# Twelve GpSimd operations of 1536 columns issued as forty-eight of 384, in a two-layer graph network on eight Trainium2 cores

## Chip, cores and metric

One Trainium2 (trn2) chip, all eight cores. The 128 graphs are split sixteen to a core, and every core runs the same program on its own graphs; nothing passes between cores. The metric is the device time of the slowest core in microseconds (us), the median of several runs.

## The reference

Everything is float32; a graph has 128 nodes of 384 features. The model is two residual blocks, `x = x + L0(relu(layernorm(x)))` and then `x = x + L1(relu(layernorm(x)))`.

L0 is a stack of two attention layers. For each layer:

```python
m_left, m_right = h @ W_left.T, h @ W_right.T
u_left, u_right = h @ m_left.T / temper, h @ m_right.T / temper
u = u_left on and above the diagonal, u_right below it (masks made from adj)
e = exp(u) * adj
attention = e / (e.sum(2) + 1e-10)
ctx = attention @ (h @ W_lin.T + b_lin)
h = relu((ctx - mean) / (std + 1e-3) * a + b)        # std with H - 1; a and b are rows of 384
```

L1 is one layer: scores `h @ h.T`, a softmax masked by the adjacency, values from three weight matrices (left of the diagonal, the diagonal itself, right of it), a sum over the neighbours, and

```python
o = relu((ctx - mean) / sqrt(var + 1e-12) * gamma + beta)   # gamma and beta are rows of 384
```

The change touches only the multiplications by `a` and `gamma` and the additions of `b` and `beta`.

## The kernel before

**Tiling.** A core holds its sixteen graphs as four groups of four (`G = 4`). The activations of a group are one tile of 128 partitions (the nodes) by 4 x 384 columns. Matmuls are done in split precision: each float32 operand is a high part (written by ScalarE) plus a low part (written by VectorE or GpSimd), and each product takes three matmuls (lines 352 to 354 and 1218 to 1220). There are no framework queues: each engine has its own instruction stream, written out by hand, and they meet at semaphores.

**L0 phase** (`l0_phase`). TensorE follows the list `order`, in which the work of layer A (first attention layer) of group t and of layer B (second) of group t - 1 alternate. GpSimd makes the masks (lines 880, 881), the small inverses (lines 888 to 901), the low halves of the values (line 907) and sums and masks the scores (lines 915, 920). When layer B of a group is done, `centre` on VectorE (line 613) subtracts the mean and divides, and GpSimd's `times_a` (line 928) and `plus_b` (line 934) multiply and add the affine rows over the whole tile `c[B]`; VectorE's `residual` (line 698) adds the result to `x`. This is so for groups 0 and 1, in iterations t = 2 and t = 3. In iteration 3, `centre(2, 4)` and `centre(A, 3)`, eight operations of line 613, stand in a row on VectorE beside `plus_b`, and TensorE's next `turn` waits for the second of them.

**L1 phase** (`l1_phase`). It begins once all engines are through L0. Groups 2 and 3 of L0 are finished inside it: group 2 by `before_times_a` and `before_plus_b` (lines 1620, 1626) in the first microseconds, group 3 by `tail_times_a` (line 1673, iteration 0) and `tail_plus_b` (line 1679, iteration 1). The end of L1 for a group is `times_gamma` (line 1139) and `plus_beta` (line 1145), run as whole tiles in iterations 1 and 2 and, for the last two groups, in other code that already works graph by graph (`before_affine`, lines 1726 and 1728; `last_add`, line 1733), which the change leaves alone.

In each of the four iterations TensorE does the scores (line 1230), turns their cross part (1242), makes twelve values in four PSUM banks, LEFT 0 to 3, RIGHT 0 to 3, SELF 0 to 3 (1218 to 1220), transposes the next group (1267) and multiplies by the attention (1218 to 1220 again). A bank is free for a new value only when VectorE's `value_out` (line 1388) has emptied it, so TensorE runs at most four values ahead of VectorE. VectorE's stream of iteration t is: moments of the last context (1374, 1380), LEFT 0, sum of scores (1420, 1422), LEFT 1, `masked` (1428, 1429), LEFT 2 and 3, moments of the next group (1374, 1380), RIGHT 0 to 3, `residual` (1448), `context_low` (1442), in iteration 0 the moments of L0's last group and line 1478, SELF 0 to 3 with the diagonal (1434), the low half of the transposed group (1487), and the contexts (1397) with line 1499. The last iteration is ordered differently (`last_iteration`).

GpSimd's stream of iteration t is: `end_inverse` (lines 1650 to 1654, 1631 to 1635), the low halves of LEFT 0 to 3 (line 1685), `front_inverse` (1640, 1631 to 1635), the low halves of RIGHT 0 to 3, `masks` of the next group (1692), and then the affine operations of that iteration. `front_inverse` is what ScalarE's `centre(FRONT)` (line 1301) needs, and TensorE's transposes (1267) need that. At the start of the phase GpSimd does `before_times_a`, `masks(0)`, `before_plus_b`, and only then iteration 0.

**Who waits for the changed operations.** Each of the twelve has one `wait_ge` ahead of it and one `then_inc` on it. None of their results is used soon: `residual` and lines 1478, 1512 on VectorE read them.

Of the kernel before, what the change touches and what calls it, by code (L numbers as in the profile page):

```python
# [29 lines left out]
ALU = mybir.AluOpType  # L30
ACT = mybir.ActivationFunctionType

P = 128
CORES = 8
G = 4
A, B = 0, 1
# [15 lines left out]
def l0_phase(nc, kept, x, adj, adj_t, w_left, w_right, w_lin_t, b_lin, ln_cols, ln_a1, ln_b1, l1_consts, l1_weights, adj_diag, x2):  # L52
    n_graphs, S, H = x.shape
# [9 lines left out]
    with ExitStack() as ctx:  # L63
# [3 lines left out]
        def sem(name):  # L67
            return kept["stack"].enter_context(nc.semaphore("l0_" + name))
# [10 lines left out]
        a1, b1 = kept["a1"], kept["b1"]  # L79
# [27 lines left out]
        c = kept["c"]  # L107
# [38 lines left out]
        end_centred, end_scaled, end_shifted, x2_ready = sem("end_centred"), sem("end_scaled"), sem("end_shifted"), sem("x2_ready")  # L146
# [716 lines left out]
        def _(pool):  # L863
# [58 lines left out]
            def times_a(g):  # L922

                pool.wait_ge(end_centred, g + 1)
                if g == 0:

                    pool.wait_ge(affine_loaded, 3 * 16)
                pool.tensor_tensor(c[B][:, :, 0:H], c[B][:, :, 0:H], a1[:, None, :].to_broadcast([P, G, H]),
                                   ALU.mult).then_inc(end_scaled, 1)

            def plus_b(g):

                pool.wait_ge(end_scaled, g + 1)
                pool.tensor_tensor(c[B][:, :, 0:H], c[B][:, :, 0:H], b1[:, None, :].to_broadcast([P, G, H]),
                                   ALU.add).then_inc(end_shifted, 1)

            for i in range(G):
                front_inverse(0, slice(i, i + 1), i + 1)
# [7 lines left out]
            for t in range(1, groups):  # L946
# [15 lines left out]
                if t == LAST:  # L962
                    times_a(t - 2)
                    sigma_inverse(A, t)
                    plus_b(t - 2)
                    values_low(B, t - 1, (0,))
                    sum_scores(B, t - 1)
                    values_low(B, t - 1, (1,))
                    mask_exp(B, t - 1)
                    values_low(B, t - 1, (2, 3))  # L970
                else:
                    if t >= 2:
                        times_a(t - 2)
                        plus_b(t - 2)
                    sum_scores(B, t - 1)
                    values_low(B, t - 1, (0,))
                    mask_exp(B, t - 1)
                    values_low(B, t - 1, (1, 2, 3))
                    sigma_inverse(A, t)
# [5 lines left out]
def l1_phase(nc, kept, x, x2, adj_t, out):  # L985
    n_graphs, S, H = x2.shape
# [10 lines left out]
    with ExitStack() as ctx:  # L997
        def sb(name, shape, dt=F32):
            return ctx.enter_context(nc.sbuf_tensor("l1_" + name, shape, dt))

        def sem(name):
            return kept["stack"].enter_context(nc.semaphore("l1_" + name))
# [8 lines left out]
        bias, gam, bet = kept["l1_consts"]  # L1011
        adj_diag = kept["adj_diag"]

        tail_x, tail_c, a1, b1 = kept["xres"], kept["c"][A], kept["a1"], kept["b1"]
        tail_rsum = sb("tail_rsum", [P, 2, G])

        before_c, before_mv, before_inv = kept["c"][B], kept["mv"], kept["inv"]
# [23 lines left out]
        c = [sb(f"c{i}", [P, G, HV]) for i in (0, 1)]  # L1041
# [29 lines left out]
        scaled, shifted, out_ready = sem("scaled"), sem("shifted"), sem("out_ready")  # L1071

        before_step = sem("before_step")
        tail_rsum_step, tail_divided, tail_centred = sem("tail_rsum_step"), sem("tail_divided"), sem("tail_centred")
        tail_step, tail_ready = sem("tail_step"), sem("tail_ready")
# [59 lines left out]
        def times_gamma(engine, done):  # L1135

            engine.wait_ge(z_ready[END], done)
            z = zc[(done - 1) % 2]
            engine.tensor_tensor(z[:], z[:], gam[:, None, :].to_broadcast([P, G, H]), ALU.mult).then_inc(scaled, 1)

        def plus_beta(engine, done):

            engine.wait_ge(scaled, done)
            z = zc[(done - 1) % 2]
            engine.tensor_tensor(z[:], z[:], bet[:, None, :].to_broadcast([P, G, H]), ALU.add).then_inc(shifted, 1)

# [461 lines left out]
        def _(pool):  # L1610
# [6 lines left out]
            def before_times_a():  # L1617

                pool.wait_ge(before_step, 3)
                pool.tensor_tensor(before_c[:, :, 0:H], before_c[:, :, 0:H], a1[:, None, :].to_broadcast([P, G, H]),  # L1620
                                   ALU.mult).then_inc(before_step, 1)

            def before_plus_b():

                pool.wait_ge(before_step, 4)
                pool.tensor_tensor(before_c[:, :, 0:H], before_c[:, :, 0:H], b1[:, None, :].to_broadcast([P, G, H]),
                                   ALU.add).then_inc(before_step, 1)

            def inverse(n, step0):

# [39 lines left out]
            def tail_times_a():  # L1670

                pool.wait_ge(tail_centred, 1)
                pool.tensor_tensor(tail_c[:, :, 0:H], tail_c[:, :, 0:H], a1[:, None, :].to_broadcast([P, G, H]),
                                   ALU.mult).then_inc(tail_step, 1)

            def tail_plus_b():

                pool.wait_ge(tail_step, 1)
                pool.tensor_tensor(tail_c[:, :, 0:H], tail_c[:, :, 0:H], b1[:, None, :].to_broadcast([P, G, H]),
                                   ALU.add).then_inc(tail_step, 1)  # L1680

            def value_low(w, i, t):

# [12 lines left out]
            def iteration(t):  # L1696
                table = jobs(t)
                if t >= 1:
                    end_inverse(t - 1)
                for i in range(G):  # L1700
                    value_low(LEFT, i, t)
                front_inverse(t)
                for i in range(G):
                    value_low(RIGHT, i, t)

                pool.wait_ge(et_masked, t + 1)
                masks(t + 1)
                if t == 0:
                    tail_inverse()
                    tail_times_a()  # L1710
                if t == 1:
                    tail_plus_b()
                if t >= 1:
                    times_gamma(pool, t)
                    plus_beta(pool, t)
# [49 lines left out]

            before_bias()
            before_times_a()

            pool.wait_ge(consts_set, 1)
            masks(0)  # L1770
            before_plus_b()
            for t in range(groups - 1):
                iteration(t)
# [81 lines left out]
```

## Times and profile before

| | us |
|---|---|
| median of 3 runs | 358.35 (358.04 to 358.64) |
| the profiled execution's own time | 357.1 |
| its span, slowest core (core 5) | 355.4 |
| spans of the eight cores | 353.6 to 355.4 |
| granted TensorE clock, eight cores | 0.971 to 0.986 |

| engine | busy us | share of the span | instructions |
|---|---|---|---|
| TensorE matmul | 330.3 | 93% | 1893 |
| VectorE | 270.6 | 76% | 572 |
| ScalarE | 169.1 | 48% | 329 |
| GpSimd | 209.3 | 59% | 216 |

In the rows, PE is TensorE, DVE is VectorE, ACT is ScalarE, POOL is GpSimd and SP the engine that issues the DMAs. A time is counted from the start of the span. The duration of an instruction includes time in which it has been issued and stands blocked: an operation that takes 0.69 us in one row and 3.62 us in another, with equal shapes, did equal work.

### The profile page before, as it was taken

How to read it: one execution, taken by the hardware profiler on the slowest of the kernel's cores; microseconds unless marked ns; L12 is line 12 of the kernel's file. 1: busy time of each engine (PE TensorE's matmuls, PEld its weight loads, DVE VectorE, ACT ScalarE, POOL GpSimd, SP SyncE). 2: the span in 40 equal slices, each digit the busy share in tenths (PEclk: the TensorE clock that was granted, in tenths of full speed). 3: DMA queues.
4: the chain of work that ended last, by engine and by line, in shares of the span. 5: the costliest groups of instructions: out<-in, count | busy, mean ns of one | idle time of the engine just before them, and what ended most of it. 6: DMA issues, size and time to landing. Idle time of an engine off the chain costs nothing. (4 is left out here: it accounts for less than half of the span.)

```text
span 355.4 us, 5235 instructions; the slowest of 8 cores (353.6 to 355.4 us)
## 1 busy us (share of the span) xinstructions
PE 330.3 (93%) x1893; PEld 306.2 (86%) x1893; DVE 270.6 (76%) x572; ACT 169.1 (48%) x329; POOL 209.3 (59%) x216
## 2 busy tenths in 40 slices
PE   7998999999999999999998999798999999995870
PEld 7787889889889889889888889797999999995860
DVE  4776775747566697647769778849999889999997
ACT  2535463635438445347462694474507607606220
POOL 4132553502830992805975615367948998977984
PEclk9999999999999999999999999998999999999985
DMA  7893270020670000266000570040164000430213
GB/s 175 231 204 116 71 226 3 9 50 3 112 147 2 1 0 2 88 172 185 8 1 2 175 187 10 0 130 19 45 176 165 24 8 1 150 119 0 90 66 112
DMA packets 26570, 29.19 MB, mean 82 GB/s; under 512 B 1328, under 2 KB 26288, under 8 KB 26544
## 3 DMA queue, kind: packets, MB, share of 16 engines
q1 hardware_dynamic: 26400, 28.65, 29.1%
q8 instruction: 15, 0.25, 0.3%
q10 hardware_dynamic: 144, 0.20, 0.2%
q14 instruction: 11, 0.09, 0.1%
HBM read 23.34 MB, written 5.51 MB: 81 GB/s over the span
## 5 line engine op out<-in xcount | busy, mean ns | idle before, releaser
L907 POOL TENSOR_TENSOR val_lo<-val,val_hi 128x384 fp32r<-128x384 f32 x31 | 31.3, 1015 | 41.1 <-ACT val_hi L465 40.6
L636 DVE TENSOR_TENSOR pt_lo<-pp,pt_hi 128x512 fp32r<-128x512 f32 x48 | 32.5, 684 | 29.4 <-ACT pt_hi L458 29.4
L458 ACT CAST pt_hi<-pp 128x512 fp32r<-128x512 f32 x48 | 28.2, 587 | 52.2 <-PE pp L354 52.2
L1218 PE MATMUL l_pq<-kept_w_hi,ht_split 128*128 128x384 f32 x144 | 49.7, 345 | 2.4 <-DVE l_val L1388 2.4
L1219 PE MATMUL l_pq<-kept_w_lo,ht_split 128*128 128x384 f32 x144 | 49.2, 341 | 0.0
L1220 PE MATMUL l_pq<-kept_w_hi,ht_split 128*128 128x384 f32 x144 | 49.0, 341 | 0.0
L1685 POOL TENSOR_TENSOR l_val_lo<-l_val,l_val_hi 128x384 fp32r<-128x384 f32 x32 | 32.4, 1037 | 5.1 <-ACT l_val_hi L1295 5.1
L880 POOL TENSOR_TENSOR m_right<-adj_n,after 128x512 f32<-128x512 f32 x8 | 10.9, 1359 | 36.1 <-DMA adj_n<-in_adj 36.1
L465 ACT CAST val_hi<-val 128x384 fp32r<-128x384 f32 x32 | 16.1, 514 | 32.7 <-DVE val L649 32.5
L1218 PEld LDWEIGHTS l_pq<-kept_w_hi,ht_split 128*128 128x128 f32 x144 | 27.5, 191 | 3.1 <-DVE l_val L1388 3.1
L1219 PEld LDWEIGHTS l_pq<-kept_w_lo,ht_split 128*128 128x128 f32 x144 | 27.7, 192 | 0.0
L1220 PEld LDWEIGHTS l_pq<-kept_w_hi,ht_split 128*128 128x128 f32 x144 | 27.6, 192 | 0.0
L915 POOL TENSOR_TENSOR eu<-um 128x512 f32<-128x512 f32 x7 | 10.0, 1432 | 27.5 <-DVE um L661 27.5
L649 DVE TENSOR_TENSOR val<-pq,bias 128x384 f32<-128x384 f32 x32 | 17.1, 550 | 7.7 <-PE pq L354 7.7
L1295 ACT CAST l_val_hi<-l_val 128x384 fp32r<-128x384 f32 x32 | 14.8, 508 | 13.8 <-DVE l_val L1388 13.8
L352 PE MATMUL pp<-ht_hi_a,kept_w_hi 128*128 128x512 f32 x54 | 21.3, 394 | 0.0
L354 PE MATMUL pp<-ht_hi_a,kept_w_lo 128*128 128x512 f32 x54 | 21.3, 394 | 0.0
L353 PE MATMUL pp<-ht_lo_a,kept_w_hi 128*128 128x512 f32 x54 | 21.3, 394 | 0.0
L353 PE MATMUL pp<-ht_split,w_hi 128*128 128x512 f32 x54 | 21.1, 390 | 0.0
L354 PE MATMUL pp<-ht_split,w_lo 128*128 128x512 f32 x54 | 21.1, 390 | 0.0
L352 PE MATMUL pp<-ht_split,w_hi 128*128 128x512 f32 x54 | 21.0, 389 | 0.0
L1388 DVE TENSOR_TENSOR l_val<-l_pq,l_bias 128x384 f32<-128x384 f32 x32 | 16.4, 543 | 3.8 <-PE l_pq L1220 3.8
(232 smaller groups left out, 1052.0 us busy)
## 6 DMA issues: line engine op xcount, KB each, us to landing
xres<-in_x SPq DMA_DIRECT2D x4, 768.0 KB, 7.3
xin<-x_scratch SPq DMA_DIRECT2D x4, 768.0 KB, 7.1
xin<-in_x SPq DMA_DIRECT2D x3, 768.0 KB, 9.4
x_scratch<-xres SPq DMA_DIRECT2D x3, 768.0 KB, 3.8
adj_tr<-in_adj_t SPq DMA_DIRECT2D x8, 256.0 KB, 5.8
adj_n<-in_adj SPq DMA_DIRECT2D x8, 256.0 KB, 7.9
l_xres<-x_scratch SPq DMA_DIRECT2D x2, 768.0 KB, 8.0
out<-l_xres SPq DMA_DIRECT2D x2, 768.0 KB, 3.7
```

The lines of the kernel that those rows point to most:

```text
L352: pe.matmul(out, l_hi, r_hi, start=(n == 0), stop=False)
L353: pe.matmul(out, l_hi, r_lo, start=False, stop=False)
L354: mm = pe.matmul(out, l_lo, r_hi, start=False, stop=(n == last))
L458: act.copy(pt_hi[:, m, w, :], bank[:]).then_inc(pt_hi_ready[s], 1)
L636: dve.tensor_tensor(pt_lo[:, m, w, :], bank[:], pt_hi[:, m, w, :].bitcast(F32), ALU.subtract).then_inc(empty, 1)
L649: dve.tensor_tensor(val[:, i, :], bank[:, 0:H], bias[:, s, :], ALU.add).then_inc(empty, 1)
L907: pool.tensor_tensor(val_lo[:, i, 0:H], val[:, i, :], val_hi[:, i, 0:H].bitcast(F32), ALU.subtract).then_inc(val_lo_ready[s], 1)
L1218: pe.matmul(out_ap, l_hi, r_hi, start=(n == 0), stop=False)
L1219: pe.matmul(out_ap, l_hi, r_lo, start=False, stop=False)
L1220: mm = pe.matmul(out_ap, l_lo, r_hi, start=False, stop=(n == last))
L1388: dve.tensor_tensor(out_buf[:, i, 0:H], bank[:, 0:H], bias[:, w, :], ALU.add).then_inc(empty, 1)
L1685: pool.tensor_tensor(val_lo[w][:, i, 0:H], val[w][:, i, :], val_hi[w][:, i, 0:H].bitcast(F32), ALU.subtract).then_inc(val_lo_ready, 1)
```

## The change

Each of the twelve operations, written before as one instruction over 4 x 384 columns with the affine row broadcast over the four graphs, is issued as four instructions of 384 columns. The wait stays ahead of the first of the four, and the semaphore is raised by the last. No order, buffer or other engine's code changes.

```diff
@@ l0_phase, times_a / plus_b
-                pool.tensor_tensor(c[B][:, :, 0:H], c[B][:, :, 0:H], a1[:, None, :].to_broadcast([P, G, H]),
-                                   ALU.mult).then_inc(end_scaled, 1)
+                for i in range(G):
+                    scaled = pool.tensor_tensor(c[B][:, i, 0:H], c[B][:, i, 0:H], a1[:], ALU.mult)
+                scaled.then_inc(end_scaled, 1)
...
@@ l1_phase, times_gamma / plus_beta
-            engine.tensor_tensor(z[:], z[:], gam[:, None, :].to_broadcast([P, G, H]), ALU.mult).then_inc(scaled, 1)
+            for i in range(G):
+                product = engine.tensor_tensor(z[:, i, :], z[:, i, :], gam[:], ALU.mult)
+            product.then_inc(scaled, 1)
...
@@ l1_phase, before_times_a / before_plus_b / tail_times_a / tail_plus_b, all alike
-                pool.tensor_tensor(before_c[:, :, 0:H], before_c[:, :, 0:H], b1[:, None, :].to_broadcast([P, G, H]),
-                                   ALU.add).then_inc(before_step, 1)
+                for i in range(G):
+                    done = pool.tensor_tensor(before_c[:, i, 0:H], before_c[:, i, 0:H], b1[:], ALU.add)
+                done.then_inc(before_step, 1)
```

## Rows read from the trace of the kernel before

**Rows 1.** chain that ended last: start us, us, what

```profile
238.43 3.62 DVE l_et L1428
...
243.97 0.44 PE l_pq L1218
...
314.14 2.94 DVE l_q L1499
```

**Rows 2.** timeline of VectorE: start us, us, operation, [idle before <-releaser]

```profile
238.43 3.62 DVE L1428 TENSOR_TENSOR l_et<-l_e,l_m_lr 128x512 f32<-128x512 f32 x1 [1.88 <-POOL l_m_lr L1692]
241.97 1.48 DVE L1429 TENSOR_TENSOR l_et<-l_e,l_m_lr 128x512 f32<-128x512 f32 x1
...
314.14 2.94 DVE L1499 SCALAR_TENSOR_TENSOR l_q<-l_z_sum,l_c 128x4 f32<-128x4 f32 x1
...
322.18 0.69 DVE L1428 TENSOR_TENSOR l_et<-l_e,l_m_lr 128x512 f32<-128x512 f32 x1 [0.29 <-ACT l_e L1325]
322.79 1.50 DVE L1429 TENSOR_TENSOR l_et<-l_e,l_m_lr 128x512 f32<-128x512 f32 x1
...
329.00 2.61 DVE L1448 SCALAR_TENSOR_TENSOR l_xres<-l_zc,l_xres 128x1536 f32<-128x1536 f32 x1
```

**Rows 3.** timeline of GpSimd beside those rows

```profile
238.30 3.21 POOL L1626 TENSOR_TENSOR c<-c,b 128x1536 f32<-128x1536 f32 x1
...
313.56 3.50 POOL L1145 TENSOR_TENSOR l_zc<-l_zc,l_beta 128x1536 f32<-128x1536 f32 x1
...
322.63 2.53 POOL L1685 TENSOR_TENSOR l_val_lo<-l_val,l_val_hi 128x384 fp32r<-128x384 f32 x2 [0.73 <-ACT l_val_hi L1295]
...
328.97 1.01 POOL L1726 TENSOR_TENSOR l_zc<-l_zc,l_gamma 128x384 f32<-128x384 f32 x1
```

**Rows 4.** windows of core 5: us, busy us (instructions) of each engine, granted clock, DMA

```profile
126.00:132.00 6.00, 6.00 (x29) 5.14 (x28) 5.31 (x6) 2.01 (x4) 5.78 (x2) 1.00 0.00 0
244.00:248.00 4.00, 4.00 (x14) 4.00 (x15) 3.90 (x12) 2.58 (x6) 2.90 (x5) 0.58 0.00 0
```

**Rows 5.** timeline of TensorE: its two longest waits in L1

```profile
243.97 0.44 PE L1218 MATMUL l_pq<-kept_w_hi,ht_split 128*128 128x384 f32 x1 [1.78 <-DVE l_val L1388]
...
328.20 0.44 PE L1218 MATMUL l_pq<-l_val_hi,l_et_hi 128*128 128x386 f32 x1 [3.58 <-DVE l_et_lo L1442]
```

**Rows 6.** core 1, window: columns as in rows 4

```profile
244.00:248.00 4.00, 4.00 (x23) 3.89 (x24) 3.90 (x13) 2.59 (x6) 2.97 (x5) 1.00 0.00 0
```

**Rows 7.** GpSimd operations by line: ns min/median/max, starts, forms

```profile
L1685 POOL TENSOR_TENSOR l_val_lo<-l_val,l_val_hi x32: 857/1010/1852, 241.5 to 342.3; 128x384 fp32r<-128x384 f32 x32
...
L1726 POOL TENSOR_TENSOR l_zc<-l_zc,l_gamma x4: 998/1010/1318, 326.1 to 343.4; 128x384 f32<-128x384 f32 x4
```

**Rows 8.** core 1, timeline of TensorE, scores of iteration 1

```profile
259.95 1.67 PE L1230 MATMUL l_pp<-ht_split 128*128 128x256 f32 x12 [0.54 <-DVE ht_split L1487]
```

**Rows 9.** all cores: span and mean granted clock

```profile
core 2: 355.1 us, clock 0.986
```

**Rows 10.** timeline of GpSimd, line 934 in L0's iteration 3

```profile
186.93 3.20 POOL L934 TENSOR_TENSOR c<-c,b 128x1536 f32<-128x1536 f32 x1
```

**Rows 11.** timeline of VectorE beside it

```profile
187.41 4.11 DVE L613 TENSOR_SCALAR xin<-xin,mv_in,inv_in 128x384 f32<-128x384 f32 x4
191.44 1.64 DVE L613 TENSOR_SCALAR c<-c,mv_a,inv_a 128x384 f32<-128x384 f32 x4
```

**Rows 12.** timeline of TensorE after it

```profile
193.13 0.33 PE L343 MATMUL pp<-ident,c 128*128 128x128 f32 x1 [0.94 <-DVE c L613]
```

**Rows 13.** timeline of ScalarE, ahead of the transposes of iteration 2

```profile
305.05 2.51 ACT L1301 ACTIVATE xin<-xres,l_inv 128x384 f32<-128x384 f32 x4 [1.60 <-POOL l_inv L1635]
```

**Rows 14.** timeline of TensorE, those transposes

```profile
307.61 1.53 PE L1267 MATMUL l_pp<-ident,xin 128*128 128x128 f32 x12
```

**Rows 15.** timeline of GpSimd at the end of iteration 1

```profile
285.46 3.51 POOL L1139 TENSOR_TENSOR l_zc<-l_zc,l_gamma 128x1536 f32<-128x1536 f32 x1
289.05 4.98 POOL L1145 TENSOR_TENSOR l_zc<-l_zc,l_beta 128x1536 f32<-128x1536 f32 x1
```

More of the change, by code:

```diff
@@ L927, in times_a @@
                     pool.wait_ge(affine_loaded, 3 * 16)
-                pool.tensor_tensor(c[B][:, :, 0:H], c[B][:, :, 0:H], a1[:, None, :].to_broadcast([P, G, H]),
-                                   ALU.mult).then_inc(end_scaled, 1)
+                for i in range(G):
+                    scaled = pool.tensor_tensor(c[B][:, i, 0:H], c[B][:, i, 0:H], a1[:], ALU.mult)
+                scaled.then_inc(end_scaled, 1)
             def plus_b(g):
                 pool.wait_ge(end_scaled, g + 1)
-                pool.tensor_tensor(c[B][:, :, 0:H], c[B][:, :, 0:H], b1[:, None, :].to_broadcast([P, G, H]),
-                                   ALU.add).then_inc(end_shifted, 1)
+                for i in range(G):
+                    moved = pool.tensor_tensor(c[B][:, i, 0:H], c[B][:, i, 0:H], b1[:], ALU.add)
+                moved.then_inc(end_shifted, 1)
             for i in range(G):
@@ L1144, in plus_beta @@
             z = zc[(done - 1) % 2]
-            engine.tensor_tensor(z[:], z[:], bet[:, None, :].to_broadcast([P, G, H]), ALU.add).then_inc(shifted, 1)
+            for i in range(G):
+                total = engine.tensor_tensor(z[:, i, :], z[:, i, :], bet[:], ALU.add)
+            total.then_inc(shifted, 1)
         block = ctx.enter_context(nc.Block())
@@ L1619, in before_times_a @@
                 pool.wait_ge(before_step, 3)
-                pool.tensor_tensor(before_c[:, :, 0:H], before_c[:, :, 0:H], a1[:, None, :].to_broadcast([P, G, H]),
-                                   ALU.mult).then_inc(before_step, 1)
+                for i in range(G):
+                    done = pool.tensor_tensor(before_c[:, i, 0:H], before_c[:, i, 0:H], a1[:], ALU.mult)
+                done.then_inc(before_step, 1)
             def before_plus_b():
                 pool.wait_ge(before_step, 4)
-                pool.tensor_tensor(before_c[:, :, 0:H], before_c[:, :, 0:H], b1[:, None, :].to_broadcast([P, G, H]),
-                                   ALU.add).then_inc(before_step, 1)
+                for i in range(G):
+                    done = pool.tensor_tensor(before_c[:, i, 0:H], before_c[:, i, 0:H], b1[:], ALU.add)
+                done.then_inc(before_step, 1)
             def inverse(n, step0):
@@ L1672, in tail_times_a @@
                 pool.wait_ge(tail_centred, 1)
-                pool.tensor_tensor(tail_c[:, :, 0:H], tail_c[:, :, 0:H], a1[:, None, :].to_broadcast([P, G, H]),
-                                   ALU.mult).then_inc(tail_step, 1)
+                for i in range(G):
+                    done = pool.tensor_tensor(tail_c[:, i, 0:H], tail_c[:, i, 0:H], a1[:], ALU.mult)
+                done.then_inc(tail_step, 1)
             def tail_plus_b():
                 pool.wait_ge(tail_step, 1)
-                pool.tensor_tensor(tail_c[:, :, 0:H], tail_c[:, :, 0:H], b1[:, None, :].to_broadcast([P, G, H]),
-                                   ALU.add).then_inc(tail_step, 1)
+                for i in range(G):
+                    done = pool.tensor_tensor(tail_c[:, i, 0:H], tail_c[:, i, 0:H], b1[:], ALU.add)
+                done.then_inc(tail_step, 1)
             def value_low(w, i, t):
```

## Prediction

> **What bounds the kernel now.** I began with the page's busy shares: TensorE's 93% says that it is the bound in most stretches, and GpSimd's 59% that its own speed is not. Twelve operations of 3.2 to 3.5 us are 39 us of GpSimd's 209, so the change can matter only through what stands behind them. Hence the chain of waits next. It is a row of matmuls except in two places, where a VectorE operation of unusual length stands in it [rows 1]: line 1428 at 238.43 (3.62 us) and line 1499 at 314.14 (2.94 us).
>
> The timeline of VectorE shows that these are no slow operations. The same line 1428 takes 0.69 us at 322.18, and line 1499 works on 4 columns [rows 2]. The timeline of GpSimd gives the reason [rows 3]: line 1626 runs from 238.30 to 241.51, and line 1428 ends 0.54 us behind it; line 1145 runs from 313.56 to 317.06, and line 1499 ends at 317.08. The VectorE operation is issued, and stands until the GpSimd operation is over. In L0 the first such operations stand beside a TensorE without a gap (126 to 132 us, 6.00 of 6.00 busy [rows 4]), so it costs nothing.
>
> What each block costs is read from TensorE. The first is followed by its wait of 1.78 us for line 1388 and, on core 5, by 4 us at a granted clock of 0.58, part of them at the lower of its two levels [rows 4, 5]; core 1, for one, keeps 1.00 there [rows 6]. The second lies on a stretch where VectorE is the bound to the end: TensorE waits 3.58 us for it at 328.20 [rows 5].
>
> **The change part by part.** *Durations.* A 384-column GpSimd operation takes 0.86 us at the least and 1.00 to 1.01 in the middle [rows 7]. Nothing shows the new form with the `c` tiles, so 0.86 and 1.01 are its bounds, s; four take 3.4 to 4.0 us, where one took 3.2 to 3.5. I take 0.93 for `c` and 0.97 for `zc`, the latter by line 1726, which has just this shape. That is 12 x 0.2 to 0.8 = 2 to 10 us more of GpSimd's time, about 6.
>
> *Who gets in between two of them.* The nearest rows are those of line 1685, which the kernel already issues by graph: two of them take 2.53 us from 322.63 to 325.16, while line 1429, issued at 322.79, ends at 324.29 [rows 2, 3]. VectorE waited for the first and ran before the second. Line 1448, issued at 329.00 beside one 384-column operation of line 1726, likewise ends (2.61 us) as if held for that one alone [rows 2, 3]. So I let them alternate.
>
> *Iteration 0, lines 1626, 1428, 1429.* After release line 1428 needs 0.54 us. It ends at 238.30 + s + 0.54, line 1429 at 238.30 + 2s + 1.08 = 241.24, where it ended at 243.45 (241.97 + 1.48): 2.2 us earlier (2.05 to 2.35 over the bounds of s). TensorE had worked until 243.97 - 1.78 = 242.19, and the freed bank now comes at about 241.8, so its wait goes. It could gain 1.78 us and the clock, but what is late next is VectorE: on core 1 the scores of iteration 1 already wait 0.54 us for line 1487 [rows 8]. So the gain is VectorE's 2.2 less some new contention, **-2.0**; bounds -1.2 (another 0.8, one more 384-column block) and -2.4.
>
> *The clock.* 4 us at 0.58 are 1.7 us of matmul time on core 5. But core 2 has a span of 355.1 at full clock there [rows 9], 0.3 below core 5, and the metric is the slowest core. **-0.3**; bounds 0 (the clock falls anyhow, on some core) and -0.3.
>
> *Last stage, lines 1139, 1145, 1499.* Four operations of line 1139 push line 1145 to about 313.9; its first quarter ends at 314.9, and line 1499 with it, not at 317.08: -2.1. If GpSimd is a little later, line 1499 slips in ahead, -2.7. I take **-2.3**, bounds -2.0 and -2.8. VectorE's stream then stands earlier to the end; TensorE's 3.58 us of waiting leaves room for it. Line 1145 ends 0.9 us later than before, at about 318, and `end_inverse` follows VectorE's moments (319.41 less 2.3) by 0.9; ScalarE needs it some 2 us after that, so nothing.
>
> *L0, line 934.* Eight operations of line 613 stand beside it, from 187.41 to 193.08 [rows 10, 11], and TensorE's `turn` waits 0.94 us for the last [rows 12]. Today they are blocked once, until 190.13, and then run; alternating, they end at 186.93 + 4s + their own 2.95: 193.3 to 193.9. **+0.3**, bounds 0 and +0.8.
>
> *Line 1620 ahead of the masks.* Four of them end at 236.9 to 237.5; the masks started at 237.11 on a DMA that had just landed. **+0.1**, bounds 0 and +0.4.
>
> *Iteration 2.* The transposes start at 307.61, ScalarE's line 1301 ends at 307.56, and it had waited for GpSimd [rows 13, 14]: no slack. GpSimd enters iteration 2 later by the growth of lines 1679, 1139 and 1145 (some 1.1 us); 0.5 us of that goes into an idle gap ahead of the low halves, more into operations that stand blocked by VectorE either way. **+0.2**, bounds 0 and +1.2. The other changed operations (928, the first 934, 1673) have idle GpSimd time behind them and no waiter; without that cover each would cost its 0.2 to 0.8.
>
> Sum: -2.0 - 0.3 - 2.3 + 0.3 + 0.1 + 0.2 = **-4.0 us**. The profiled execution took 357.1 (span 355.4 and 1.7 around it) and would take 353.1. The median of the runs is 1.25 above it, so I forecast 358.35 - 4.0 = 354.4. The bounds added up are -5.5 and +0.0; four terms will hardly all fall badly, so I take 352.9 to 356.5 as this case's own range.
>
> **The rivals.** *GpSimd falls behind in iteration 2.* Beside the last operation of iteration 1 VectorE's line 1512 held GpSimd up once, 4.98 - 3.50 = 1.5 us [rows 15]. In quarters, each can be held up, each time by another VectorE operation; if some 2.5 us come together there, the transposes wait, and that stage pays +2.4 where I put +0.2: 357.1 - 4.0 + 2.2, or by the median 356.6. For it speaks the slack of 0.05 us, against it that few VectorE operations between 282 and 295 are of the kind that blocked anywhere. The rule of the Trainium skill that bears on this is in "SBUF — State Buffer", section "Who interferes with whom": whichever starts first holds the shared ports for its whole instruction, so GpSimd loses turns too. By that rule the price is as just worked out, and the trace agrees in both directions. Chance 0.14.
>
> *The ports are not handed over (slower).* Line 1685 has a semaphore wait ahead of each operation; the new quarters have none. If GpSimd keeps the ports over four, every block lasts 4s in place of 3.2 to 3.5: +0.5 us at line 1428, +0.7 at 1499 (with 1139's growth), +0.4 in L0, +0.3 at the masks, +0.4 in iteration 2, in all +2.3, 360.6. It decides from the point where line 1428 of iteration 0 stays above 3.5 us. Against it: the two operations of line 1685, between which the trace shows no idle time. Chance 0.06.
>
> *Nothing comes out.* TensorE is busy 93%, and both gains could be taken up by waits behind them: 358.3. Against it: in iteration 0 the next wait is VectorE's own, and at the end none is left. Chance 0.06.
>
> **How the numbers follow.** Forecast 0.74, late GpSimd 0.14, no handover 0.06, nothing 0.06. A difference of 0.2% (0.7 us) is about what a measurement of this kernel can tell from none. Faster by more: 0.74 + 0.13 = 0.87; within: 0.06; slower: 0.07. The range reaches from the forecast's low end over the first rival: 352.9 to 357.2.
>
> **What would show it.** Right: line 1428 in iteration 0 and line 1499 at the end each below 1.6 us, GpSimd quarters of 0.86 to 1.0 us, TensorE's wait of 1.78 us gone, its clock at 1.00 behind it, its wait at 328 shorter by some 2.3, GpSimd's busy time about 215 us. Wrong: those two lines still near 3 us (no handover); a wait of TensorE of over 1 us at the transposes of iteration 2 (GpSimd late); a new wait between 245 and 262 that is as long as the one removed (the first term re-spent). What makes the prediction wrong as a whole is above all the slowest core: a core with another disturbance would hide up to a microsecond of it.

## The result, and the profile after

The changed kernel takes 354.04 us (median of four executions, 353.81 to 354.45), the kernel before 358.42 beside it. The ratio is 0.9884, 95% interval 0.9868 to 0.99: 4.4 us less. In a second comparison on another chip (below) it is 353.69 against 357.45, ratio 0.9895 (0.9881 to 0.9909). Some executions, whatever the kernel, fall into a slower state in which the cores of one die run at a lower clock; every median, ratio and trace here is of the others. The profiled execution is 354.24 us, its span 352.5 (slowest core: core 1; the cores lie between 350.8 and 352.5). Against the profiled execution of before that is only 2.9 us less; what the rest is comes under the last two points on the prediction.

The page of the changed kernel, busy time of the engines:

```profile
PE 329.4 (93%) x1893; PEld 303.9 (86%) x1893; DVE 267.5 (76%) x572; ACT 169.2 (48%) x329; POOL 214.4 (61%) x252
```

GpSimd does 36 operations and 5.1 us more; VectorE, with the same 572, is 3.1 us less busy. Busy time of VectorE includes time in which an operation has been issued and stands blocked, so this is where the gain shows on the page. Lines behind the change have moved: 1428 and 1429 are now 1434 and 1435, 1499 is 1505, 1512 is 1518, 1626 is 1634, 1145 is 1150, 1139 is 1142, 1620 is 1627, 1685 is 1695.

Timeline of VectorE, changed kernel, core 1:

```profile
187.66 3.85 DVE L613 TENSOR_SCALAR xin<-xin,mv_in,inv_in 128x384 f32<-128x384 f32 x4
191.43 1.64 DVE L613 TENSOR_SCALAR c<-c,mv_a,inv_a 128x384 f32<-128x384 f32 x4
...
239.11 1.43 DVE L1434 TENSOR_TENSOR l_et<-l_e,l_m_lr 128x512 f32<-128x512 f32 x1 [2.57 <-POOL l_m_lr L1702]
240.46 1.35 DVE L1435 TENSOR_TENSOR l_et<-l_e,l_m_lr 128x512 f32<-128x512 f32 x1
...
286.23 1.03 DVE L1505 SCALAR_TENSOR_TENSOR l_q<-l_z_sum,l_c 128x4 f32<-128x4 f32 x1
287.19 2.64 DVE L1518 SCALAR_TENSOR_TENSOR xres<-c,xres 128x1536 f32<-128x1536 f32 x1
...
313.32 0.88 DVE L1505 SCALAR_TENSOR_TENSOR l_q<-l_z_sum,l_c 128x4 f32<-128x4 f32 x1
```

Timeline of GpSimd beside it:

```profile
187.31 3.98 POOL L936 TENSOR_TENSOR c<-c,b 128x384 f32<-128x384 f32 x4
...
238.97 4.54 POOL L1634 TENSOR_TENSOR c<-c,b 128x384 f32<-128x384 f32 x4
243.47 3.64 POOL L1695 TENSOR_TENSOR l_val_lo<-l_val,l_val_hi 128x384 fp32r<-128x384 f32 x4
...
284.27 3.93 POOL L1142 TENSOR_TENSOR l_zc<-l_zc,l_gamma 128x384 f32<-128x384 f32 x4
288.29 5.33 POOL L1150 TENSOR_TENSOR l_zc<-l_zc,l_beta 128x384 f32<-128x384 f32 x4
...
309.15 3.93 POOL L1142 TENSOR_TENSOR l_zc<-l_zc,l_gamma 128x384 f32<-128x384 f32 x4
313.16 3.92 POOL L1150 TENSOR_TENSOR l_zc<-l_zc,l_beta 128x384 f32<-128x384 f32 x4
```

The two long blocks are gone: in iteration 0 the mask product falls from 3.62 to 1.43 us, at the end line 1505 from 2.94 to 0.88 [rows 2]. Each now stands for one quarter: 1505 is issued at 313.32, the first quarter of 1150 runs from 313.16 to about 314.17, and 1505 ends at 314.20. Elsewhere there is a new loss. At the end of iteration 1 line 1505 waits for the third quarter of 1142 (to about 287.24), and then line 1518 for the fourth as well (to 288.21), and takes 2.64 us.

Timeline of TensorE, changed kernel, core 1, its waits between 240 and 330:

```profile
252.49 1.53 PE L1273 MATMUL l_pp<-ident,xin 128*128 128x128 f32 x12 [0.40 <-ACT xin L1307]
...
259.10 1.66 PE L1236 MATMUL l_pp<-ht_split 128*128 128x256 f32 x12 [0.59 <-DVE ht_split L1493]
...
325.34 0.44 PE L1224 MATMUL l_pq<-l_val_hi,l_et_hi 128*128 128x386 f32 x1 [1.53 <-DVE l_et_lo L1448]
```

TensorE's wait of 1.78 us behind the mask products is gone, the one of 3.58 is now 1.53 [rows 5], and the one ahead of the scores stands at 0.59 as it was 0.54 [rows 8]. A wait of 0.40 at the transposes of iteration 0 is new on this core.

**The span in stages.** To place what is gained and lost, the span of every profile was cut at six events that each core has. The table gives the mean over the eight cores in us; the numbers in brackets are the range over the cores, where it matters. A: to the first score matmul of L1. B: to the start of line 1428 in iteration 0. C: to the scores of iteration 1. D, E: to the scores of iterations 2 and 3. F: to the end of the last `context_low` (line 1442). G: to the end of the core's span.

| kernel | A | B | C | D | E | F | G | span |
|---|---|---|---|---|---|---|---|---|
| before | 230.16 | 7.78 (7.57 to 8.06) | 21.69 (21.60 to 22.27) | 26.23 | 26.30 | 14.92 | 27.37 (27.26 to 27.52) | 354.45 |
| changed | 229.99 | 8.23 (7.98 to 8.75) | 20.02 (19.99 to 20.12) | 26.22 | 27.09 | 12.88 | 27.28 | 351.70 |
| e1 last beta addition alone | 230.02 | 8.19 | 21.75 | 26.22 | 26.30 | 12.47 | 27.27 | 352.21 |
| e2 line 1626 alone | 230.07 | 7.99 | 20.09 | 26.23 | 26.30 | 14.92 | 27.52 (27.22 to 27.87) | 353.11 |
| e3 both of these | 229.97 | 8.01 (7.57 to 8.64) | 20.02 | 26.22 | 26.30 | 12.47 | 27.24 | 350.24 |
| e4 all but iteration 1's | 229.65 | 8.14 | 20.01 | 26.22 | 26.30 | 12.88 | 27.24 | 350.44 |
| e7 e3 in halves | 230.41 | 8.36 | 20.87 | 26.23 | 26.30 | 13.28 | 27.33 | 352.77 |
| e8 e3 in eighths | 230.19 | 7.97 | 20.86 (20.48 to 22.64) | 26.20 | 26.27 | 13.26 | 26.45 | 351.22 |
| e5 line 1499 later | 230.32 | 8.17 | 21.91 | 27.42 | 28.58 | 12.63 | 27.30 | 356.34 |
| e6 e3 and e5 | 230.51 | 7.92 | 20.09 | 27.43 | 28.58 | 13.60 | 26.44 | 354.57 |
| e9 1499 later, last only | 229.96 | 8.22 | 21.65 | 26.23 | 26.30 | 12.64 | 27.29 | 352.29 |
| e10 e2 and e9 | 230.07 | 7.90 | 20.07 | 26.22 | 26.30 | 12.64 | 27.25 | 350.45 |

D, E and F agree within 0.15 us over the eight cores of each kernel. B also holds waits for a DMA. A and B differ between two traces of one and the same kernel by up to 0.4 us (A: 229.99 and 229.56 for the changed kernel), so smaller differences there say nothing. From before to changed: -0.17 + 0.45 - 1.67 - 0.01 + 0.79 - 2.04 - 0.09 = -2.7 us.

### The profile page after: what moved, and what is told of

Same layout as the page of the kernel before. It is cut to its first block and busy times, and to the rows that moved or that the text cites. A ratio compares the mean times of both kernels' runs of the same rounds, so it can differ in the third digit from the quotient of the medians.

```text
span 352.5 us, 5271 instructions; the slowest of 8 cores (350.8 to 352.5 us)
## 1 busy us (share of the span) xinstructions
PE 329.4 (93%) x1893; PEld 303.9 (86%) x1893; DVE 267.5 (76%) x572; ACT 169.2 (48%) x329; POOL 214.4 (61%) x252
## 5 line engine op out<-in xcount | busy, mean ns | idle before, releaser
L907 POOL TENSOR_TENSOR val_lo<-val,val_hi 128x384 fp32r<-128x384 f32 x31 | 30.2, 980 | 38.1 <-ACT val_hi L465 37.5
L1224 PE MATMUL l_pq<-kept_w_hi,ht_split 128*128 128x384 f32 x144 | 49.3, 342 | 0.8 <-DVE l_val L1394 0.6
L1225 PE MATMUL l_pq<-kept_w_lo,ht_split 128*128 128x384 f32 x144 | 48.4, 336 | 0.0
L1226 PE MATMUL l_pq<-kept_w_hi,ht_split 128*128 128x384 f32 x144 | 48.4, 336 | 0.0
L1224 PEld LDWEIGHTS l_pq<-kept_w_hi,ht_split 128*128 128x128 f32 x144 | 27.1, 188 | 2.1 <-DVE l_val L1394 2.1
L1226 PEld LDWEIGHTS l_pq<-kept_w_hi,ht_split 128*128 128x128 f32 x144 | 27.1, 188 | 0.0
```

The source lines that it names most:

```text
L907: pool.tensor_tensor(val_lo[:, i, 0:H], val[:, i, :], val_hi[:, i, 0:H].bitcast(F32), ALU.subtract).then_inc(val_lo_ready[s], 1)
L1224: pe.matmul(out_ap, l_hi, r_hi, start=(n == 0), stop=False)
L1225: pe.matmul(out_ap, l_hi, r_lo, start=False, stop=False)
L1226: mm = pe.matmul(out_ap, l_lo, r_hi, start=False, stop=(n == last))
```

## The experiments

The theory was that two of the twelve operations carry the whole gain, because a VectorE operation that is next on the path is issued while each of them runs, and is held for one piece instead of for the whole. The first rival was that GpSimd's order or its later finish matters rather than the length of one instruction.

**e1: only the last beta addition.**

```diff
-            engine.tensor_tensor(z[:], z[:], bet[:, None, :].to_broadcast([P, G, H]), ALU.add).then_inc(shifted, 1)
+            if done == groups - 2:
+                for i in range(G):
+                    piece = engine.tensor_tensor(z[:, i, :], z[:, i, :], bet[:], ALU.add)
+                piece.then_inc(shifted, 1)
+            else:
+                engine.tensor_tensor(z[:], z[:], bet[:, None, :].to_broadcast([P, G, H]), ALU.add).then_inc(shifted, 1)
```

> Only the last whole-tile addition of beta (L1, iteration 2) is issued as four; the other eleven operations stay whole. Theory (a VectorE operation waits for the GpSimd operation in progress, and gets in behind it): the operation on the 4-column tile q behind the last context waits 0.1 to 1.0 us instead of 2.9, everything behind it is earlier by as much, so 2.0 to 2.8 us less than before, and nothing changes ahead of it. The stages up to the scores of iteration 3 stay as before. Rival (the gain at the end needs the other splits too, since GpSimd's last addition ends later): under 1.5 us.

Measured: 354.56 against 357.44 us, ratio 0.992 (0.99 to 0.9939). That is 2.9 less, just above the 2.0 to 2.8 expected; the mean span falls by 2.2. Stage F is 12.47 for 14.92, -2.45, and C to E stay. In its timeline of VectorE (core 1) line 1499, here 1504, has almost nothing left to wait for:

```profile
314.09 0.46 DVE L1504 SCALAR_TENSOR_TENSOR l_q<-l_z_sum,l_c 128x4 f32<-128x4 f32 x1
```

The theory holds for this part. F is also 0.4 shorter than in the changed kernel. There `times_gamma` in four pieces takes 3.93 for 3.51 us and pushes the addition back, so that line 1505 waits for 0.4 us more of the first quarter: 0.88 for 0.46.

**e2: only line 1626.**

```diff
-                pool.tensor_tensor(before_c[:, :, 0:H], before_c[:, :, 0:H], b1[:, None, :].to_broadcast([P, G, H]),
-                                   ALU.add).then_inc(before_step, 1)
+                for i in range(G):
+                    piece = pool.tensor_tensor(before_c[:, i, 0:H], before_c[:, i, 0:H], b1[:], ALU.add)
+                piece.then_inc(before_step, 1)
```

> Only the addition of b to group 2 in the first microseconds of L1 is issued as four. Theory: the first mask product of L1 waits under 1 us instead of 2.9, the scores of iteration 1 come 1.2 to 1.9 us earlier in the phase, TensorE's wait of 1.8 us is gone, later stages keep their length: 1.2 to 2.0 us less than before. Rival (the gain is used up by waits behind it, as iteration 0 is bound by VectorE and ScalarE too): under 0.6 us.

Measured: 355.67 us, ratio 0.9946 (0.9927 to 0.9966), 1.9 less. Stage C is 20.09 for 21.69, and F is untouched at 14.92. Theory holds.

**e3: these two, the other ten whole.**

> Both of the former at once, ten operations whole. Theory (only these two of the twelve splits earn anything, the other ten cost): the gains add, 3.3 to 4.5 us less than before, and faster than the changed kernel by 0.5 to 1.3 us, because the stretch from the scores of iteration 2 to those of iteration 3 stays 26.3 us instead of 27.1. Rival (the ten others earn something where the trace shows no wait): equal to the changed kernel or slower.

Measured: 352.64 us (352.34 to 352.94), ratio 0.9865 (0.9844 to 0.9887). The gains add: C 20.02, F 12.47. The median is 4.8 us below the kernel before, more than the 3.3 to 4.5 expected; the mean span is 4.2 below. E is 26.30, as in the kernel before, where the changed kernel has 27.09.

**e4: the changed kernel with the three operations of iteration 1 whole** (`tail_plus_b`, and `times_gamma` and `plus_beta` of that iteration).

> All operations in four except the three of L1's iteration 1 (addition of b to the last group, gamma and beta of the first). Theory (the 0.8 us that the changed kernel loses ahead of the scores of iteration 3 come from VectorE's two operations behind the context of iteration 1, which wait for a quarter each where before they waited once): that stretch goes back to 26.3 us, 0.6 to 0.9 us less than the changed kernel. Rival (the loss comes from the other quarters or from earlier ones pushing GpSimd's stream): it stays near 27.1 us.

Measured: 352.96 us, ratio 0.9875 (0.9854 to 0.9896). By the medians that is 1.1 us below the changed kernel, by the ratios 0.3, which is within the noise of both; the stage that the expectation names decides. E is back at 26.30. Timeline of VectorE, core 1, where lines 1499 and 1512 are 1511 and 1524:

```profile
285.81 1.15 DVE L1511 SCALAR_TENSOR_TENSOR l_q<-l_z_sum,l_c 128x4 f32<-128x4 f32 x1
286.89 1.75 DVE L1524 SCALAR_TENSOR_TENSOR xres<-c,xres 128x1536 f32<-128x1536 f32 x1
```

Beside whole operations line 1511 waits once, to the end of `times_gamma`, and line 1524 runs right behind it, ahead of `plus_beta`: 2.83 us for both, against 3.60 in the changed kernel (287.19 + 2.64 - 286.23). The difference of 0.8 is that of stage E. e4 takes two things back at once, this second hold and the longer GpSimd stream. Which of them made stage E longer is seen in the timeline of GpSimd, at the low halves of LEFT 1 to 3 in iteration 2, first the kernel before (core 5), then the changed one (core 1):

```profile
298.63 2.67 POOL L1685 TENSOR_TENSOR l_val_lo<-l_val,l_val_hi 128x384 fp32r<-128x384 f32 x3 [0.54 <-ACT l_val_hi L1295]
```

```profile
297.82 2.66 POOL L1695 TENSOR_TENSOR l_val_lo<-l_val,l_val_hi 128x384 fp32r<-128x384 f32 x3 [0.55 <-ACT l_val_hi L1301]
```

GpSimd stands idle for the same half microsecond in both, waiting for ScalarE, which itself had waited for VectorE's mask products (0.95 and 0.97 us). So GpSimd is not what comes late there; VectorE's stream is.

**e7 and e8: the two operations of e3 in two pieces of 768 and in eight of 192 columns.**

The first diff is e7's, the second e8's, added lines alone; the last beta addition is cut likewise. The halves keep the broadcast of the affine row, so they also separate the length of an instruction from the form of its operand.

```diff
+                for i in range(0, G, 2):
+                    piece = pool.tensor_tensor(before_c[:, i:i + 2, 0:H], before_c[:, i:i + 2, 0:H],
+                                               b1[:, None, :].to_broadcast([P, 2, H]), ALU.add)
```

```diff
+                for i in range(G):
+                    for h in (slice(0, H // 2), slice(H // 2, H)):
+                        piece = pool.tensor_tensor(before_c[:, i, h], before_c[:, i, h], b1[:, h], ALU.add)
```

> The same two operations in two of 768 columns each, ten whole. Theory (the block is the rest of the piece in progress): pieces of 1.65 to 1.75 us; the first mask product of L1 ends 1.6 us earlier, but the second one waits for the second half, so the two together only about 0.7 us earlier; the q operation about 1.8 us earlier. In all 1.8 to 2.6 us less than before, 1 to 2 us more than with four pieces. Rival (any gap between two GpSimd operations is enough, the size does not matter): equal to four pieces within 0.3 us.

> The same two operations in eight of 192 columns each, ten whole. Theory (the block is the rest of the piece in progress, pieces of about 0.45 to 0.6 us): the two mask products end another 0.6 to 0.9 us earlier and q another 0.2 to 0.5 us, against GpSimd's stream later by 1 us or so in iteration 0 and in the last one; between 0.8 us less and 0.4 us more than with four pieces. Rival (each additional piece costs as much as it frees): more than 0.5 us above four pieces.

Measured: halves 355.08 us, ratio 0.9928 (0.9915 to 0.9941); eighths 355.98, ratio 0.9949 (0.9935 to 0.9963). Halves fall between whole operations and quarters, as the theory says, though the gain of 3.0 is above the 1.8 to 2.6 expected. Their mask products in the timeline of VectorE (core 1):

```profile
237.66 2.11 DVE L1434 TENSOR_TENSOR l_et<-l_e,l_m_lr 128x512 f32<-128x512 f32 x1 [1.39 <-POOL l_m_lr L1700]
239.69 2.18 DVE L1435 TENSOR_TENSOR l_et<-l_e,l_m_lr 128x512 f32<-128x512 f32 x1
```

In quarters they take 1.43 and 1.35, in eighths 1.01 and 1.09 (core 0). Eighths make the products shorter still, and yet the kernel is slower than with quarters, by the ratios some 3 us; here the rival of the second expectation gives the right time. The mean stages tell part of it: C is 20.86 against 20.02, F and G together 39.71 in both. The rest is the distance of the slowest core from the mean: 2.5 us over the five executions of e8, 0.7 over the four of e3. In the profiled execution, the fastest of e8, C is 22.64 on the worst core (core 2), and the metric is the slowest core. The timeline of GpSimd on that core:

```profile
238.68 5.11 POOL L1634 TENSOR_TENSOR c<-c,b 128x192 f32<-128x192 f32 x8
243.76 4.63 POOL L1693 TENSOR_TENSOR l_val_lo<-l_val,l_val_hi 128x384 fp32r<-128x384 f32 x4
...
250.00 1.69 POOL L1643 TENSOR_TENSOR l_inv<-l_inv,num 128x4 f32<-128x4 f32 x1
```

The eight pieces take 5.11 us, for 4.54 in quarters; then the low halves take 4.63 (3.64 in the changed kernel). So late, the last step of `front_inverse` is issued at 250.00, just behind the start of VectorE's line 1484 (249.91 to 251.63), and is held for it: 1.69 us for 0.20. It ends at 251.69. TensorE's timeline there:

```profile
254.29 1.91 PE L1273 MATMUL l_pp<-ident,xin 128*128 128x128 f32 x12 [3.09 <-ACT xin L1307]
```

That is the prediction's first rival, GpSimd late for `front_inverse`, in iteration 0 and with smaller pieces. The granted clock between 256 and 260 us is then 0.66 on that core. Core 0 has the same late `front_inverse` (held 1.70 us, TensorE's wait 2.47) and keeps a clock of 1.00: its C is 21.07. So of core 2's 22.64 some 1.6 us come with the lower clock. On the six other cores the step is not held, and C is 20.49 to 20.57.

**e5: nothing split, but line 1499 behind the moments of its context, in every iteration.** It tests another way to take line 1499 out from behind line 1145: the moments (`bn_stats`, line 1374), which read one SBUF tile, come to stand beside line 1145 in its place.

```diff
-                dve.scalar_tensor_tensor(q[:, 0, :], z_sum[:, t % 2, :], SUM_EPS, c[t % 2][:, :, H], ALU.mult,
-                                         ALU.add).then_inc(q_ready, 1)
...
+            def norm_sums(t):
+
+                dve.scalar_tensor_tensor(q[:, 0, :], z_sum[:, t % 2, :], SUM_EPS, c[t % 2][:, :, H], ALU.mult,
+                                         ALU.add).then_inc(q_ready, 1)
...
                     moments(END, t - 1, c[(t - 1) % 2])
+                    norm_sums(t - 1)
```

> The kernel before, all twelve GpSimd operations whole; on VectorE the operation on the 4-column tile q (two inputs in SBUF) is issued behind the moments of the same context (one input in SBUF) and no longer ahead of them. Theory (only VectorE operations that need what the GpSimd operation holds wait for it, others run beside it): the moments of the last context run beside the whole addition of beta without a wait, q then waits 0.3 to 0.8 us for its end, and the last stage is 2.0 to 2.6 us shorter although nothing is split. Rival (VectorE stands as a whole while a long GpSimd operation runs, whatever it does): the moments wait instead of q, nothing is gained.

Measured: 358.83 against 358.06 us, ratio 1.0024 (1.0014 to 1.0035), slower: a miss as a whole. Stage F does what was expected, 12.63. But D is 27.42 (+1.2) and E 28.58 (+2.3). The timeline of GpSimd in iteration 1 (core 2) shows why: `end_inverse` waits for line 1499, here 1452, which comes only at 267.17, 3.9 us after the last context (263.24), and is itself held for `tail_times_a` (1.07 us).

```profile
265.00 3.21 POOL L1678 TENSOR_TENSOR c<-c,a 128x1536 f32<-128x1536 f32 x1 [4.91 <-DVE c L1509]
268.38 0.20 POOL L1655 TENSOR_TENSOR l_q<-l_q 128x4 f32<-128x4 f32 x1 [0.17 <-DVE l_q L1452]
```

The low halves behind it slip onto VectorE's second mask product, 1.51 us at 271.65 where 0.7 is its own time.

**e6: e3 with that move.**

> The kernel with only two operations in four (addition of b to group 2, last addition of beta), and q behind the moments as well. Theory: the quarter that q waited for (0.5 to 0.9 us) no longer delays the moments, but q itself may meet another quarter behind them: 0 to 0.8 us less than with the two splits alone. Rival (the two remedies are worth the same microseconds and the second adds nothing): equal within 0.2 us.

Measured: 357.25 us, ratio 0.9975 (0.9966 to 0.9985), by the ratios 3.9 above e3: a miss. D and E lose the same 1.2 and 2.3 as in e5.

**e9: the move for the last context alone. e10: e9 with line 1626 in four. e11, e12: the changed kernel and e3 once more.** All four beside each other on one chip, where the kernel before took 357.45 us (357.12 at the least).

> Nothing is split; line 1499 is written behind the moments for the last context alone, so iterations 0 to 2 stay as in the kernel before. Theory (the run with line 1499 moved in every iteration lost its gain in iterations 0 to 2, because the small inverses and the low halves came later there, and not because the move itself is bad): the last stage shortens by 2.0 to 2.5 us (end of et_lo in the last iteration less start of its scores 12.4 to 12.9, from 14.92), scores of iteration 1 to 2 and 2 to 3 stay at 26.2 and 26.3, and the whole is 1.9 to 2.7 us below the kernel before. Rival (ScalarE and TensorE need line 1499 where it stands): the last stage shortens by under 1 us.

> before_plus_b in four, and line 1499 behind the moments for the last context alone, in place of the split of the last beta addition. Theory: the two gains add (1.9 and some 2.3), so that it stands level with the kernel that splits two operations, within 0.5 us, since in both the last stage no longer waits for the whole GpSimd operation; 3.6 to 4.4 us below the kernel before. Rival (the block is only moved on to another VectorE operation): at least 1 us above the kernel that splits two operations.

> The changed kernel again, all twelve operations in four, beside the others on one chip. Both theories: 3.9 to 4.4 us below the kernel before; it serves to compare the two-operation split with it directly.

> Only before_plus_b and the last beta addition in four, once more, beside the changed kernel. Theory (the ten other splits cost some 0.8 us in iteration 2 and 0.4 in the last stage, and bring nothing): 0.8 to 1.5 us below the changed kernel. Rival (the difference between the earlier runs was one between chips): within 0.4 us of it.

| kernel | us (range) | ratio (95%) |
|---|---|---|
| e9 1499 later, last only | 355.35 (354.59 to 355.8) | 0.9937 (0.9924 to 0.995) |
| e10 e9 and line 1626 in four | 353.12 (352.81 to 353.34) | 0.988 (0.9864 to 0.9895) |
| e11 changed kernel | 353.69 (353.29 to 354.04) | 0.9895 (0.9881 to 0.9909) |
| e12 two operations in four | 353.01 (352.25 to 353.09) | 0.9872 (0.9858 to 0.9886) |

e9 gains 2.2 us without any split, and D and E stay at 26.23 and 26.30, so e5 lost through iterations 0 and 1 and not by the move as such. In e9's timeline of VectorE (core 3) the moments run at their own speed beside the whole of line 1145, which GpSimd does from 313.33 to 316.83:

```profile
313.90 1.94 DVE L1374 BATCH_NORM_STATS2 l_stats<-l_c 128x6 f32<-128x384 f32 x4
315.95 0.38 DVE L1380 BATCH_NORM_AGGREGATE l_mv<-l_stats 128x2 f32<-128x6 f32 x4
316.24 0.60 DVE L1452 SCALAR_TENSOR_TENSOR l_q<-l_z_sum,l_c 128x4 f32<-128x4 f32 x1
```

e11 is 3.8 us below the kernel before, 0.1 less than expected. e10 stands level with e12. e12 is 0.68 us below e11, a little under the 0.8 expected. The first pair differed by 1.40 (354.04 and 352.64), but on different chips; by the ratios beside each one's kernel before (0.9884 and 0.9865) that is 0.7 too. The four executions of e12 all lie below the four of e11, while the intervals of their ratios overlap slightly. The mechanism of the 1.2 us (0.8 in E, 0.4 in F) is shown by the stages; that the metric gains all of it is not. So two operations in four, or e10, is the best version found: about 1.3% below the kernel before.

## Why the prediction was right or wrong

The predicted 354.4 us is 0.4 from the median measured. Its mechanism, an operation held for the GpSimd instruction that is under way, and handed its turn between two quarters, is shown by e1 to e3 and e7. The terms themselves were less good than their sum, and in the profiled executions they add to 2.9, not 4.0; that the median fell by 4.4 and met the forecast so closely is in part luck. The prediction also added its bounds up wrongly: its own terms give -5.5 and -0.8, not +0.0. The forecast does not rest on that.

- **Durations.** Predicted 0.93 us a quarter for `c`, 0.97 for `zc`, GpSimd's busy time about 215. Undisturbed quarters: 3.63 us for four of line 1627 (0.91), 3.93 and 3.92 of 1142 and 1150 (0.98); busy 214.4. Right.
- **Handover.** The rival in which GpSimd keeps the ports over four quarters is excluded: 1.43 us for line 1434, below its mark of 3.5. The two rows of line 1685 from which the handover was read [rows 3] were good evidence although a semaphore wait stands ahead of each of those.
- **Iteration 0: predicted -2.0, measured -1.6** (the least stage C over the cores: 21.60 to 19.99). The wait and its end came as predicted: from the start of line 1428 to the end of 1429 5.02 us before, 2.70 after. Of these 2.3 some 0.7 were given back by VectorE's own stream. The four diagonal operations (line 1440 now) take 2.97 us together on core 1 of the changed kernel and 1.98 on core 1 of the kernel before. Timeline of VectorE, changed kernel, the first two of them:

```profile
253.34 0.98 DVE L1440 SCALAR_TENSOR_TENSOR l_e_diag<-l_e,adj_diag,ident 128x128 f32<-128x128 f32 x1
254.25 0.08 DVE L1440 DVE_READ_ACCUMULATOR l_e_diag<-l_e,adj_diag,ident 128x1 f32 x1
254.25 0.94 DVE L1440 SCALAR_TENSOR_TENSOR l_e_diag<-l_e,adj_diag,ident 128x128 f32<-128x128 f32 x1
```

  Counted from the start of the mask products, VectorE's diagonal operations come 2.6 us earlier than before (253.34 - 239.11 = 14.23, before 255.18 - 238.35 = 16.83), but GpSimd's low halves of RIGHT only 0.8 (249.85 - 239.11 = 10.74, before 249.89 - 238.35 = 11.54), and so more diagonal operations fall beside those low halves. They cost 1.0 us more and the low half of the attention (1448) 0.1, while line 1484 takes 0.4 less (2.05, before 2.47): together the 0.7. The prediction had this effect in its bound of -1.2 ("some new contention") but only 0.2 of it in its value.
- **Masks: predicted +0.1, measured +0.4.** The least stage B is 7.57 us with line 1620 whole (before, e1, e3) and 7.98 with it in four (changed, e4). It is the full growth of that operation, 3.21 to 3.63, the upper bound given: on five of the eight cores of the changed kernel, and on four of the kernel before, the masks start right behind it and wait for no DMA.
- **Iteration 2: predicted +0.2, measured +0.8.** The step that failed. The prediction took the loss to be GpSimd's, behind an idle gap. GpSimd's `end_inverse` is indeed 1.2 us later against the scores of iteration 2 (293.58 - 285.31 = 8.27 now, 294.00 - 286.92 = 7.08 before), near the 1.1 given, and the idle gap behind it takes that up, but what passes the delay on is VectorE: line 1518 is held for one more quarter, and the mask products of iteration 2, the low halves, `front_inverse`, ScalarE's `centre` and the transposes all follow 0.8 later (transposes at 306.79 - 285.31 = 21.48, before 307.61 - 286.92 = 20.69). e4 shows that iteration 1's operations cause it, and the unchanged gap ahead of the low halves (0.54 and 0.55 us, above) that they do so through VectorE. It lies near the rival "GpSimd falls behind", whose place is right and whose price, 2.4, and carrier are not. The rule cited from the Trainium skill, "SBUF — State Buffer", section "Who interferes with whom", has two sides here: the instruction that has started keeps the shared ports to its end, and with four pieces there are four starts. The trace agrees: line 1518 waits for the fourth piece of 1142 and then runs to 289.83, and line 1150, issued at 288.29, waits for it in turn and takes 5.33 us for 3.92 undisturbed. GpSimd was held there once, by 1.4 us, as before (4.98 for 3.50), and not once for each quarter.
- **Last stage: predicted -2.3, measured -2.04** (F), within its bounds of -2.0 and -2.8. e1 gives -2.45; the other 0.4 went with the splitting of `times_gamma`, which the prediction had counted.
- **L0, line 934: predicted +0.3, measured -0.3.** Eight operations of line 613 took 5.67 us from the first start to the last end [rows 11] and take 5.41. They alternate, but four quarters of line 936 take 3.98 us, 1.00 each, with one of them in each gap (0.91 undisturbed), so that their own time does not add to GpSimd's as I had summed it. TensorE's wait behind them is 0.68, before 0.94 [rows 12].
- **The clock: predicted -0.3; some -0.5 is likely, but not shown.** The place named, core 5 of the kernel before at 244 us, cost that core 0.67 (stage C 22.27 against 21.60). I overlooked a second one: after TensorE's wait of 3.58 us the granted clock of seven of the eight cores falls. Windows of core 7 of the kernel before, then of core 1 of the changed kernel (granted clock third from the right):

```profile
328.00:336.00 8.00, 8.00 (x34) 8.00 (x34) 7.86 (x13) 1.19 (x3) 7.84 (x7) 0.68 0.27 100
```

```profile
328.00:336.00 8.00, 7.04 (x40) 6.43 (x39) 7.86 (x16) 0.98 (x2) 7.92 (x8) 1.00 0.26 98
```

  On core 7 the matmuls of 384 columns then start every 0.32 us, at the lower level of 1.2 GHz; timeline of TensorE, core 7, kernel before:

```profile
327.53 0.69 PE L1218 MATMUL l_pq<-l_val_hi,l_et_hi 128*128 128x386 f32 x1 [3.58 <-DVE l_et_lo L1442]
328.02 0.53 PE L1219 MATMUL l_pq<-l_val_lo,l_et_hi 128*128 128x386 f32 x1
328.34 0.53 PE L1220 MATMUL l_pq<-l_val_hi,l_et_lo 128*128 128x386 f32 x1
```

  Core 4 of the same kernel starts them every 0.18 us (327.06, 327.24, 327.42) before its clock falls. Where this wait is about 1.5 us or less the clock behind it is 1.00 on all eight cores (changed, e1, e3, e4, e5, e9 to e12); where it is between, it falls on some: on five cores of e7 and two of e8 (1.9 us), on two of e6 (2.25). Where it is kept it falls again (e2: 0.74 to 0.97 on seven cores), and there stage G is up to 27.87 against 27.22 on the core that kept its clock. In the kernel before the cost there is small, G being 27.26 to 27.52. Over executions the slowest core and a low clock go together. In the eight of the kernel before in the last comparison two to four cores have a mean clock below 0.98, the slowest core is one of them in seven, and lies 1.2 us above the mean of the cores (355.80 and 354.57). In the four of the changed kernel beside them no core is below 0.98, and the slowest is 0.8 above the mean (351.98 and 351.21). So 0.5 of the 3.8 us there is distance between the slowest core and the mean; that the clock makes this distance is argued from these counts, and no run separates it from other delays.
- **The rest.** The mean over the cores falls by 2.7 us between the two profiled executions and by 3.4 between those groups of executions. The second trace of the changed kernel (e11) places the difference: its mean span is 351.03, 3.4 below the kernel before. Against the first trace its stages A and B are 0.43 and 0.21 shorter (229.56 for 229.99, 8.01 for 8.23), and C to G agree within 0.05. The granted clock in stage A is 1.00 on all cores of both, so the clock is not the reason; what else differs there stays open. The prediction took its sum to the median unchanged and was close in part because of this.

## What to carry to other kernels

When an engine stands blocked behind a long instruction of the engine it shares ports with, split that instruction into pieces, but only where the timeline shows a blocked operation on the path: two of twelve splits brought everything, and the rest cost 0.8 us where a second VectorE operation followed the blocked one and met another piece. Size the pieces by both engines' slack: halves left 0.8 us on each of the two, eighths made GpSimd late for its own next result on two of the eight cores traced. And look first whether the order can be changed, as in e9, so that an operation that does not share the ports runs beside the long one; but move it only in the iteration in which its result is not needed early.

## What the runs showed of the hardware that was not expected

- GpSimd hands over between pieces that have no semaphore wait between them (lines 1434, 1505 and 613 each got in behind one quarter), and takes its turn back ahead of the next VectorE operation, even when that one follows at once (line 1505, then 1518). Two VectorE operations in a row can therefore lose two pieces, where beside a whole instruction they lose one remainder.
- A piece has a price of its own: 3.50 us for line 1145 whole (e9), 3.64 in two pieces (e7), 3.92 in four (e1), and 4.49 in eight, which gives 0.14 us for each more.
- The moments (`bn_stats`, one SBUF input) take 1.94 us for four beside a whole GpSimd operation (e9), no more than with GpSimd idle (2.08 us at 82.17 on core 1 of the kernel before), while a 4-column operation with two SBUF inputs is held for 2.94. The Trainium skill says this in "SBUF — State Buffer", section "Who interferes with whom": a VectorE instruction with at most one SBUF input, outside the 2-port performance modes, does not contend with GpSimd. e9 agrees for the moments. One tile as input is not enough by itself: line 613, a `tensor_scalar` on one SBUF tile, took 2.93 us when issued beside line 934 and 0.47 undisturbed (kernel before, core 5), though beside its tile it reads only two values for each partition.
